# Three PSUM banks for turning the probabilities, s2 partly in SBUF, and the z pass in two pieces

### What is the reference?

```python
s1, s2 = (h @ W[:256]) @ a_w, (h @ W[256:]) @ a_w        # h: x after layer norm
e = s1[:, None] + s2[None, :] + a_b
e = jnp.where(e >= 0, e, 0.2 * e)
e = jnp.where(adj > 0, e, -9e15)                          # adj: 2048 x 2048
x = x + softmax(e, axis=1) @ (h @ fc_w + fc_b)
...                                                       # then layer norm and experts, added to x
```

### What was edited?

PSUM: s2 keeps three banks, its last 512 columns are copied to SBUF (s2_tail) by ACT; the freed bank makes three turning banks, and five for the values. The z pass is a piece of 1536 columns and one of 512, with pt_lo of the next tile's quad 1 between them. The mask for tile t+3 (before: t+4, behind the z pass) stands ahead of pt_lo of the next tile's quad 0. ACT computes the relu part of the first half before that of the row maximum, and POOL adds the first half before it sums the maximum. The loops of PE and ACT over the tiles are written out.

```diff
+    TURNS = 3
+    S2_COLS = (QUADS - 1) * BANK
...
+        s2_tail = at("s2_tail", LOW + 16 * K, [P, N - S2_COLS])
...
-        bank = [ctx.enter_context(nc.psum_tensor(f"bank{i}", [P, BANK], F32)) for i in range(4)]
-        s2_rows = ctx.enter_context(nc.psum_tensor("s2_rows", [P, N], F32))
-        s2_bank = [s2_rows[:, c * BANK:(c + 1) * BANK] for c in range(QUADS)]
-        turn_bank, attn_bank, early_bank = bank[0:2], bank[2:4], bank[0:4]
-        rows_bank, wide_bank = s2_bank, bank[0:2]
-        h_bank, y_bank, xt_bank = s2_bank, bank[2:4], bank[0:2]
+        bank = [ctx.enter_context(nc.psum_tensor(f"bank{i}", [P, BANK], F32)) for i in range(5)]
+        s2_rows = ctx.enter_context(nc.psum_tensor("s2_rows", [P, S2_COLS], F32))
+        s2_bank = [s2_rows[:, c * BANK:(c + 1) * BANK] for c in range(QUADS - 1)]
+        turn_bank, attn_bank, tail_bank = bank[0:TURNS], bank[3:5], bank[3]
+        rows_bank, wide_bank = s2_bank + bank[2:3], bank[0:2]
+        h_bank, y_bank, xt_bank = s2_bank + bank[2:3], bank[3:5], bank[0:2]
 
         def value_bank(t):
-            return bank[t % 4] if t < T - 4 else bank[2 + t % 2]
+            return bank[t % 5] if t < T - 4 else bank[3 + t % 2]
...
-                    sp.wait_ge(z_ready, 2 * k + par + 1)
+                    sp.wait_ge(z_ready, 4 * k + 2 * par + 2)
...
-                pool.wait_ge(relu_ready, 3 * t + 1)
-                pool.tensor_tensor(e_max[:, par:par + 1], z_max[:, par:par + 1],
-                                   relu_max[:, par:par + 1], ALU.add).then_inc(e_max_ready, 1)
-                pool.wait_ge(e_max_ready, t + 1)
-                pool.tensor_tensor(neg_max[:, par:par + 1], e_max[:, par:par + 1], minus_one[:, :], ALU.mult)\
-                    .then_inc(neg_max_ready, 1)
                 for half in range(2):
                     cols = slice(half * N // 2, (half + 1) * N // 2)
-                    pool.wait_ge(relu_ready, 3 * t + 2 + half)
+                    pool.wait_ge(relu_ready, 3 * t + 1 + 2 * half)
                     pool.tensor_tensor(z[:, par, cols], z[:, par, cols], relu_part[:, cols], ALU.add)\
                         .then_inc(e_ready, 1)
+                    if half == 0:
+                        pool.wait_ge(relu_ready, 3 * t + 2)
+                        pool.tensor_tensor(e_max[:, par:par + 1], z_max[:, par:par + 1], relu_max[:, par:par + 1],
+                                           ALU.add).then_inc(e_max_ready, 1)
+                        pool.wait_ge(e_max_ready, t + 1)
+                        pool.tensor_tensor(neg_max[:, par:par + 1], e_max[:, par:par + 1], minus_one[:, :], ALU.mult)\
+                            .then_inc(neg_max_ready, 1)
...
-                act.wait_ge(z_ready, t + 1)
+                act.wait_ge(z_ready, 2 * t + 2)
                 act.activation(relu_max[:, par:par + 1], z_max[:, par:par + 1], ACT.Relu,
                                scale=(1 - SLOPE) / SLOPE, bias=s1_pos[:, bass.ds(t, 1)]).then_inc(relu_ready, 1)
 
             def relu(t, par, half):
 
                 cols = slice(half * N // 2, (half + 1) * N // 2)
+                act.wait_ge(z_ready, 2 * t + 1 + half)
...
-                copy(pt_hi[:, q, :], turn_bank[q % 2][:, :]).then_inc(pt_hi_ready, 1)
+                copy(pt_hi[:, q, :], turn_bank[(QUADS * t + q) % TURNS][:, :]).then_inc(pt_hi_ready, 1)
...
+                    relu(t + 2, par, 0)
                     relu_row(t + 2, par)
-                    relu(t + 2, par, 0)
...
+            act.wait_ge(s2_psum, QUADS)
+            copy(s2_tail[:, :], tail_bank[:, :]).then_inc(s2_tail_ready, 1)
...
-            for t in range(0, 2):
-                attention(t, t % 2)
-            with act.Fori(1, T // 2 - 2) as k:
-                for par in range(2):
-                    attention(2 * k + par, par)
-            for t in range(T - 4, T - 1):
+            for t in range(T - 1):
...
-                vec.tensor_tensor_reduce(z[:, par, :], adj_sb[:, par, :], s2_rows[:, :], 1.0, -3.0e38,
+                cols = slice(0, S2_COLS)
+                vec.tensor_tensor_reduce(z[:, par, cols], adj_sb[:, par, cols], s2_rows[:, :], 1.0, -3.0e38,
+                                         ALU.add, ALU.max, z_part[:, par:par + 1]).then_inc(z_ready, 1)
+
+            def spread_tail(t, par):
+
+                cols = slice(S2_COLS, N)
+                vec.wait_ge(z_ready, 2 * t + 1)
+                vec.tensor_tensor_reduce(z[:, par, cols], adj_sb[:, par, cols], s2_tail[:, :], 1.0, z_part[:, par:par + 1],
                                          ALU.add, ALU.max, z_max[:, par:par + 1]).then_inc(z_ready, 1)
 
             def rest_turned(t, q):
                 vec.wait_ge(pt_hi_ready, 4 * t + q + 1)
-                vec.tensor_tensor(pt_lo[:, q, :], turn_bank[q % 2][:, :], pt_hi[:, q, :].bitcast(F32), ALU.subtract)\
+                vec.tensor_tensor(pt_lo[:, q, :], turn_bank[(QUADS * t + q) % TURNS][:, :], pt_hi[:, q, :].bitcast(F32), ALU.subtract)\
                     .then_inc(pt_lo_ready, 1)
...
+                if ahead:
+                    mask(t + 3, 1 - par, (t + 3) // 2)
                 if following:
                     rest_turned(t + 1, 0)
                 if ahead:
                     masked(t + 3)
                     spread_s2(t + 3, 1 - par)
-                if not static or t + 4 < T:
-                    mask(t + 4, par, half + 2)
                 if following:
                     rest_turned(t + 1, 1)
+                if ahead:
+                    spread_tail(t + 3, 1 - par)
...
-            vec.wait_ge(s2_psum, QUADS)
+            vec.wait_ge(s2_psum, QUADS - 1)
             masked(0)
             spread_s2(0, 0)
+            vec.wait_ge(s2_tail_ready, 1)
+            spread_tail(0, 0)
             for t in range(0, 4):
                 rest_value(t)
             spread_s2(1, 1)
+            spread_tail(1, 1)
...
             masked(2)
             spread_s2(2, 0)
-            mask(3, 1, 1)
...
-                if t >= 4:
-                    pe.wait_ge(v_ready, t - 3 if t < T - 4 else t - 1)
+                if t == 3:
+                    pe.wait_ge(s2_tail_ready, 1)
+                if t >= 5:
+                    pe.wait_ge(v_ready, t - 4 if t < T - 4 else t - 3 if t < T - 2 else t - 1)
...
-                if isinstance(t, int) and t == 0 and q < 2:
-                    pe.wait_ge(v_ready, T - 8 + q + 1)
+                if t == 0 and q < TURNS:
+                    pe.wait_ge(v_ready, T - 4)
                 else:
-                    pe.wait_ge(pt_lo_ready, 4 * t + q - 1)
+                    pe.wait_ge(pt_lo_ready, QUADS * t + q - TURNS + 1)
                 for j in range(JQ):
                     c = (JQ * q + j) * P
-                    mm = pe.transpose(turn_bank[q % 2][:, j * P:(j + 1) * P], probs[:, par, c:c + P], ident[:, :])
+                    mm = pe.transpose(turn_bank[(QUADS * t + q) % TURNS][:, j * P:(j + 1) * P], probs[:, par, c:c + P], ident[:, :])
...
-            for q in range(2):
+            for q in range(TURNS):
                 turn(0, 0, q)
             for t in range(T - 4, T):
                 value(t)
-            for q in range(2, QUADS):
+            for q in range(TURNS, QUADS):
...
```

More of the change, by code:

```diff
@@ L93, in graph_attention_experts @@
         z_max = sb("z_max", [P, 2])
+        z_part = sb("z_part", [P, 2])
         relu_max = sb("relu_max", [P, 2])
@@ L257, in graph_attention_experts @@
         c2_ready = sem("c2_ready")
-        s2_psum = sem("s2_psum")
+        s2_psum = sem("s2_psum"); s2_tail_ready = sem("s2_tail_ready")
         bias_zero = sem("bias_zero"); bias_hi = sem("bias_hi"); bias_ready = sem("bias_ready")
@@ L347, in _ @@
             sp.wait_ge(e_ready, 2 * T)
-            sp.wait_ge(z_ready, T)
+            sp.wait_ge(z_ready, 2 * T)
             for g in range(XG):
@@ L591, in _ @@
                 act.wait_ge(xt_turned, unit + 1)
-                copy(xn_t_hi[:, unit % DB, unit // DB * BANK:(unit // DB + 1) * BANK], early_bank[unit % 4][:, :])\
+                copy(xn_t_hi[:, unit % DB, unit // DB * BANK:(unit // DB + 1) * BANK], bank[unit % 5][:, :])\
                     .then_inc(xn_t_rounded, 1)
+            act.wait_ge(s2_psum, QUADS)
+            copy(s2_tail[:, :], tail_bank[:, :]).then_inc(s2_tail_ready, 1)
             def round_value(t):
@@ L601, in _ @@
             act.wait_ge(s1_ready, 1)
+            relu(0, 0, 0)
             relu_row(0, 0)
-            relu(0, 0, 0)
             for t in range(2, 4):
@@ L610, in _ @@
             act.wait_ge(s1_ready, 2)
+            relu(1, 1, 0)
             relu_row(1, 1)
-            relu(1, 1, 0)
             for t in range(8, 10):
@@ L844, in _ @@
                 vec.wait_ge(xn_t_rounded, unit + 1)
-                vec.tensor_tensor(xn_t_lo[blocks], early_bank[unit % 4][:, :], xn_t_hi[blocks].bitcast(F32),
+                vec.tensor_tensor(xn_t_lo[blocks], bank[unit % 5][:, :], xn_t_hi[blocks].bitcast(F32),
```

(15 more changed lines are left out.)

### What did one profiled run look like?

One profiled execution on the slowest core, in us unless ns is written; L12 is line 12 of the kernel. 1 busy time (PEld: TensorE's weight loads), 2 busy tenths in 40 slices (PEclk: granted clock), 3 DMA queues, 4 the chain that ended last, 5 costly groups with the idle time before them and its releaser, 6 DMA issues.

```text
span 500.3 us, 10880 instructions
## 1 busy us (share of the span) xinstructions
PE 462.7 (92%) x3633; PEld 438.4 (88%) x3633; DVE 367.4 (73%) x644; ACT 318.8 (64%) x546; POOL 239.5 (48%) x232
## 2 busy tenths in 40 slices
PE   7599879899998999986999999999999999999992
PEld 7587779898898995976989999999999999999981
DVE  4978698889888673793598878777777777656670
ACT  1636678778787874202486666666666666679980
POOL 2316376767666600086415555555555544457512
PEclk9799899999999999998899999999999999999997
DMA  7315345453538008981102222222222222222100
GB/s 259 156 46 208 126 166 214 146 231 146 232 131 318 14 1 256 353 276 54 44 11 45 41 42 43 41 34 41 42 42 39 42 32 32 37 39 34 19 5 1
DMA packets 28402, 50.53 MB, mean 101 GB/s; under 512 B 3618, under 2 KB 23028, under 8 KB 26324
## 3 DMA queue, kind: packets, MB, share of 16 engines
q1 hardware_dynamic: 20884, 40.83, 23.1%
q0 software_dynamic: 7488, 9.32, 10.9%
HBM read 41.74 MB, written 9.31 MB: 102 GB/s over the span
## 4 chain that ended last, share of the span: by engine, by line
PE 49%; DMA 1%; DVE 1%; issue 1%; POOLq 0%; ACT 0%; POOL 0%; DVEq 0%; ACTq 0%
PE bank L1396 22%; PE s_rows L1358 18%; PE s_rows L1375 5%; PE bank L1341 2%; PE bank L1401 2%; DMA out<-y_sb,add_now 1%; DMA x_rows<-xn_dram,gather_now 1%; POOLq L65 0%; DVE h_lo L1113 0%; DVE w_lo L1088 0%; DVE w_lo L1068 0%; DVE h_hi L1111 0%; ACT w_hi L516 0%; POOL x_rows L465 0%; ACT y_sb L721 0%
## 5 line engine op out<-in xcount | busy, mean ns | idle before, releaser
L481 POOL DMA_INDIRECT out<-y_sb,add_now x39 | 73.9, 1895 | 105.2 <-ACT y_sb L721 80.2
L711 ACT ACTIVATE h_full<-s_rows,b_cols 128x256 f32<-128x256 f32 (+1 forms) x184 | 69.6, 445 | 50.1 <-DVE h_lo L1113 47.8
L431 POOL TENSOR_TENSOR z<-z,relu_part 128x1024 f32<-128x1024 f32 x32 | 76.7, 2399 | 32.5 <-ACT relu_part L542 31.1
L516 ACT ACTIVATE w_hi<-w_sb 128x1024 fp32r x76 | 78.0, 1056 | 15.9 <-PE s_rows L1358 14.0
L1396 PE MATMUL bank<-w_hi,h_hi 128*128 128x256 f32 x304 | 86.6, 285 | 0.9 <-DVE w_lo L1088 0.9
L1396 PE MATMUL bank<-w_lo,h_hi 128*128 128x256 f32 x304 | 86.0, 283 | 0.0
L1396 PE MATMUL bank<-w_hi,h_lo 128*128 128x256 f32 x304 | 85.9, 283 | 0.0
L1239 PE MATMUL bank<-v_hi,pt_hi 128*128 128x258 f32 x256 | 77.7, 303 | 0.0
L1358 PE MATMUL s_rows<-xt_hi,w_hi 128*128 128x256 f32 x256 | 74.8, 292 | 0.0
L1358 PE MATMUL s_rows<-xt_hi,w_lo 128*128 128x256 f32 x256 | 73.4, 287 | 0.0
L1358 PE MATMUL s_rows<-xt_lo,w_hi 128*128 128x256 f32 x256 | 73.3, 286 | 0.0
(11 more groups left out here) (200 smaller groups left out, 1069.5 us busy)
## 6 DMA issues: line engine op xcount, KB each, us to landing
adj_sb<-adj SPq DMA_DIRECT2D x16, 1024.0 KB, 4.8
w_sb<-L_ffn_W SPq DMA_DIRECT2D x16, 512.0 KB, 5.6
w_sb<-L_ffn_W SPq DMA_DIRECT2D x8, 1024.0 KB, 11.9
x_sb<-x SPq DMA_DIRECT2D x4, 512.0 KB, 5.4
out<-x_sb SPq DMA_DIRECT2D x4, 512.0 KB, 6.0
xn_dram<-xn SPq DMA_DIRECT2D x4, 512.0 KB, 6.0
x_rows<-xn_dram,gather_now POOLq DMA_INDIRECT x39, 2.9
out<-y_sb,add_now POOLq DMA_INDIRECT x39, 3.9
```

What stands on the lines that cost most here:

```text
L431: pool.tensor_tensor(z[:, par, cols], z[:, par, cols], relu_part[:, cols], ALU.add)\
L481: pool.indirect_dma_start(out=out, out_offset=bass.IndirectOffsetOnAxis(ap=add_now[:, par, h:h + 1], axis=0), in_=y_sb[:, par, h, :], in_o ...
L516: return act.activation(dst, src, ACT.Copy)
L711: act.activation(h_full[:, b % 2, i * n:(i + 1) * n], h_bank[k][:, i * n:(i + 1) * n], ACT.Relu, bias=b1_cols[:, bass.ds(e * FB + m * b + ...
```

### What were the times without the change?

| | |
|---|---|
| time, median of 3 | 503.28 us (502.01 to 504.98) |
| profiled execution | 502.07 us, span 500.3 us |
| PE busy | 462.7 us (92%) |
| DVE, ACT, POOL busy | 367.4, 318.8, 239.5 us |
| mask, 128x2048, one on DVE | 1762 ns |
| pt_lo, 128x512, one on DVE | 682 ns |
| granted PE clock, 40:50, 50:60, 60:70 us | 1.00, 0.83, 1.00 |
| PE busy in 160:180 us | 20.00 us |

### Faster or slower?

Faster: a run takes 3.4% less time than it did.

The changed kernel takes 486.57 us (median of 4, 485.52 to 487.18), against 503.26 us before: a ratio of 0.9664, with a 95% interval of 0.9631 to 0.9697, or 16.7 us less. The profiled execution's span is 484.7 us, 15.6 us less than before (the profiled execution of the kernel before, 502.07 us, was one of its faster ones, which is why the spans differ by less than the medians).

The account below looks back on a forecast made before the run. The prediction took DVE's own work to bound each new attention tile at 7.6 us; 503.3 us less 10.7 us in the tiles and 1.5 us in the values' stage gave 491.1 us, range 486 to 497.

Parts of the forecast that it names:

- The ring: In the attention tiles, PE waits 9.7 us for pt_lo while DVE waits 16.1 us for pt_hi, which hangs on PE's transposes.
- PE's floor: In the last attention tiles, without mask or z pass, PE is never idle and a tile takes 7.49 us.
- That the third bank frees PE: In the attention tiles, each transpose waits for the pt_lo three quads back instead of two, finished over 1 us ahead.
- DVE sets the new tile at 7.6 us: In the attention, DVE's 7.33 us plus about 0.2 sets the tile; 12 tiles times 0.89 gives 10.7 us saved.
- The values' stage: Fifth bank and moved mask remove most of PE's 2.2 us wait for v_lo there; 1.5 us saved.
- The low clock: In the values' stage, the low clock behind PE's v_lo wait perhaps goes too; no separate size within the 1.5 us.
- Behind the attention: After the attention, nothing should change but its start; no saving was counted.
- The way in which it could have become slower: In the attention, moved mask and split pass lengthen DVE's tile to 8.7 us, kernel 506 us; slower given chance 0.03.

### Why was the prediction right, and what it mis-sized?

The forecast was 491 us with a range of 486 to 497; the kernel takes 486.57 us, inside the range but only 0.6 us from its fast end. The saving was put at 12.2 us and is 16.7 us, or 15.6 us between the two profiled executions, by which the parts below are sized. The ring and what breaks it were right; that DVE would set the new tile was not, and three sizes were off: the tiles gave 2.4 us more than forecast, the stage before them 0.5 us less, and what follows them 1.5 us where nothing was forecast.

**Main cause of the outcome.** Before the change, PE's transposes of the next tile's quad 3 waited for the pt_lo of quad 1 (DVE's last reading of the PSUM bank that the transposes go to), which stood in DVE's order behind the whole z pass and the mask, 3.88 us after the z pass began; DVE in turn waited for pt_hi, which hangs on PE's transposes. That ring, each engine waiting for the other, made a tile 8.49 us long where PE needs 7.49. The change breaks it, and PE's wait for pt_lo, 9.7 us, falls to zero. It breaks it twice over: with the third turning bank taken out again the kernel took 487.61 us, with DVE's old order put back it took 489.28 us, and only with both undone did it take 507.03 us. In the kernel before, moving the mask ahead of quad 0's pt_lo alone gave 492.37 us, on two banks, with the z pass whole; of the 9.6 us that this took off the span, 6.9 lie in the tiles and 2.8 before them. The third bank was tried only together with the split pass, which frees it.

**The ring and PE's floor: right.** The prediction read the floor of 7.49 us from the last tiles, which have neither mask nor z pass, and the ring from PE's wait for pt_lo beside DVE's wait for pt_hi. Both held.

**That the third bank frees PE: right, but not the only cure.** The prediction named the bank first and gave the moved mask no part of the ring's price. Two banks with the new order do nearly the same: 487.61 against 486.57 us, ratios to before whose intervals overlap (0.9665 to 0.9739 and 0.9631 to 0.9697). Beside the new order, the third bank's worth is within what the runs can tell apart.

**DVE sets the new tile at 7.6 us: wrong, the term that was mis-sized.** The sum was 12 tiles times 0.89 us (8.49 less 7.6), 10.7 us; the tiles gave 13.1 us. First, the tile is 7.49 us, not 7.6: DVE's work was taken as a fixed 7.33 us plus 0.2, but 0.54 us of it was its mask, 1.76 us under GpSimd's add and 1.22 us apart from it. In the early tiles after the change the mask takes 1.31 us and DVE steps every 7.02 us with two z pieces, while PE is full; so PE is the limit. That is 12 times 0.11, 1.3 us. Second, the first of PE's twelve stalls is longer than the rest: there PE goes from one group of transposes to the next in 3.84 us (62.20 to 66.04) instead of 1.86, 1.98 us lost in that tile where the other eleven lose 1.00 us each, 1.0 us more. The two make up 2.3 of the 2.4 us. The first stall and a later one, before the change:

```profile
62.20 0.60 PE L1226 MATMUL bank<-ident,probs 128*128 128x128 f32 x4
...
66.04 0.66 PE L1226 MATMUL bank<-ident,probs 128*128 128x128 f32 x4 [1.81 <-DVE pt_lo L866]
...
117.01 0.66 PE L1226 MATMUL bank<-ident,probs 128*128 128x128 f32 x4 [0.73 <-DVE pt_lo L866]
```

**The values' stage: nearly right in size (1.5 us forecast, 1.0 us seen), wrong in the reason given for part of it.** PE's 2.2 us wait for v_lo is gone, but a new one of 1.15 us stands before the first transposes, because they now wait for the first twelve v_lo, where before they waited for nine and ten; with two banks it is 1.15 us as well. The low clock was perhaps to go; it moved. The granted clock is 0.84 in 40:50 us after, where it was 0.83 in 50:60 us before. In 46.80:49.30 us it is 0.50, the lower of its two levels, 1.2 of 2.4 GHz; before that PE had stood idle for those 1.15 us. The twelve transposes there took 2.80 us. In the kernel with DVE's old order the same twelve came after the same wait at a granted clock of 1.00 and took 1.51 us, and PE came from their start through the next six multiplications of the values in 2.14 us instead of 3.77. So the low clock costs 1.6 us here, and such a wait does not bring it every time. The transposes, first in the changed kernel, then in the one with DVE's old order:

```profile
46.82 2.80 PE L1245 MATMUL bank<-ident,probs 128*128 128x128 f32 x12 [1.15 <-DVE v_lo L920]
```

```profile
46.94 1.51 PE L1245 MATMUL bank<-ident,probs 128*128 128x128 f32 x12 [1.15 <-DVE v_lo L919]
```

With two banks the first multiplication came at 53.4 us, with three at 55.7 us. Of these 2.3 us, 1.6 us is that low clock and 0.7 us is left; with DVE's old order, at full clock on both sides, the start also came 0.7 us later with three banks (55.5 against 54.8 us).

**Behind the attention: a small rest.** Taken as unchanged; the profiles show 1.5 us less (311.1 against 312.6 us). The profiles of the six experiments, with the same work there, put that part at 311.3 to 313.0 us, a spread of 1.7 us, so the 1.5 us cannot be told from the variation between executions; no run isolated it.

**The way in which it could have become slower** was DVE stretched to 8.7 us a tile by two SBUF operands or GpSimd's traffic. That mechanism exists, and it is what made the kernel with both cures undone slower than before: the z pass's last 512 columns took 1.63 us instead of 0.73 us beside GpSimd's add, and the tile 9.02 us. In the middle tiles of the changed kernel these columns take 0.73 us; there it is the mask that GpSimd's add lengthens, to 1.79 us, and the lengthening meets slack instead of a ring.

**What the split pass is for.** With the mask moved, the loops written out, two banks and the z pass whole, the kernel took 491.36 us and a tile 7.74 us, with DVE never idle. Adding the split pass with s2's last columns in SBUF, the earlier first half on ACT and GpSimd, and the values' fifth bank brought 487.61 us and 7.49 us. In that kernel GpSimd's add ends sooner beside the mask, which takes 1.78 us instead of 2.17. Which of the three does it was not separated; from the code alone, the split lets ACT begin before the pass ends, and the new order on GpSimd puts the first half's add ahead of the row maximum. Written-out loops alone are worth little: 501.99 us, a ratio to before of 0.9973 (0.9953 to 0.9994).

### What carries over to other kernels?

Where one engine waits for a buffer and the engine that frees it waits in turn, write down what stands in the second engine's order between two releases. Moving one independent operation (here a mask of 1.8 us) across a release can be worth as much as another bank, and costs no memory; two cures of one ring do not add up, so test each without the other. Before calling an engine's busy time its floor, look whether the same instruction is shorter elsewhere in the trace.

### What did the runs show of the hardware?

**DVE and GpSimd hold each other up, and the waiting counts as busy.** The mask (one SBUF input, SBUF output, 2048 elements) takes 1.22 us when no add of GpSimd is under way at its start, and 1.31, 1.79, 2.17 or 2.27 us as more of it falls into the add. In each of these four cases it ends 1.08 or 1.09 us after the add does, wherever it began. The last 512 columns of the z pass, with both inputs in SBUF, take 0.73 us, or 0.94 to 2.14 us when they begin during an add. The whole z pass with one input in PSUM took 2.27 or 2.28 us every time, also across an add. The Trainium skill, page "SBUF — State Buffer", section "Who interferes with whom", says that GpSimd shares a port pair with a DVE instruction such as the mask in its two-port mode, and with one that has two SBUF inputs while GpSimd reads SBUF, that the later one waits for the whole instruction of the earlier, and that a DVE instruction with at most one SBUF input outside those modes does not contend. The trace agrees in all but a small part: a mask that waited out the add would end 1.22 us after it, and it ends 1.09 us after. Which mode the mask ran in is not shown by the trace. GpSimd's timeline of the changed kernel shows the other side as well:

```profile
100.81 2.40 POOL L429 TENSOR_TENSOR z<-z,relu_part 128x1024 f32<-128x1024 f32 x1 [1.31 <-ACT relu_part L548]
103.17 1.18 POOL L433 TENSOR_TENSOR e_max<-z_max,relu_max 128x1 f32<-128x1 f32 x1
104.42 0.19 POOL L436 TENSOR_TENSOR neg_max<-e_max,minus_one 128x1 f32<-128x1 f32 x1
```

The mask started at 102.51 us, under the add that ended at 103.21; it ended at 104.30 us. GpSimd's sum of one column began at 103.17 us and ended at 104.35 us, 1.18 us for an instruction that takes 0.19 us alone. An add of GpSimd that began 0.17 us after a mask (at 64.17 us, with DVE's old order) took 3.29 us instead of 2.40.

**An engine can show no idle time and yet not be the limit.** From about 97 to 150 us, DVE in the changed kernel waits for no other engine and takes 7.49 us a tile, though in 62:90 us it did the same work in 7.02 us. The mask took up the difference: 1.31 us while it started 2.17 us after GpSimd's add, 1.79 us once it started 1.70 us after it. The add in the early tile whose mask starts at 67.28 us:

```profile
65.11 2.40 POOL L429 TENSOR_TENSOR z<-z,relu_part 128x1024 f32<-128x1024 f32 x1 [0.86 <-ACT relu_part L548]
```

This reading, that DVE drifts forward until its mask runs into the add and so falls into PE's step, rests on the trace alone; no run moved the add by itself to try it.
